# Attention with the softmax weights stationary and the values streaming, sums as a column of the values

## What was changed

The stationary operand becomes a 128-token block of `ph` or `pl`, and the values stream: for `ph` 130 columns (64 high, a column of ones, a column of zeros, 64 low), for `pl` 65 columns (64 high and the ones). The sums come out as column 64 of the accumulator, tokens on partitions; VectorE adds the two halves and divides at the end of each head. The value tiles get the two extra columns where they are made. After the last head TensorE transposes the outputs (32 blocks of 128x128, float32), and ScalarE and VectorE split them into two float16 parts. Scores and values alternate pair by pair, the values four pairs late.

```diff
+VW = 2 * DH + 2
+ONE = DH
-        vs = [m.sb(f"vs{i}", [P, NH, CK // P, 2 * DH], F16) for i in range(2)]
+        vs = [m.sb(f"vs{i}", [P, NH, CK // P, VW], F16) for i in range(2)]
...
+            for v in vs:
+                nc.gpsimd.memset(v[:, :, :, ONE:ONE + 1], 1.0).then_inc(unit_ready, 1)
+                nc.gpsimd.memset(v[:, :, :, ONE + 1:ONE + 2], 0.0).then_inc(unit_ready, 1)
...
-LAG = 1
+LAG = 4
...
             def end(h):
                 dve.wait_ge(pv_done, h * HP + HP + RING)
-                dve.wait_ge(o_out, h * 48 + 48)
-                nc.vector.tensor_copy(parts[:, 0, :], acc[:, 0, :]).then_inc(acc_read, 1)
-                nc.vector.tensor_copy(parts[:, 1, :], acc[:, 1, :]).then_inc(acc_read, 1)
...
+                for b in range(2):
+                    nc.vector.tensor_copy(av[:, 2 * b:2 * b + 2, :], acc[:, b, 0:2 * VW].rearrange("p (t c) -> p t c", c=VW)
+                                          ).then_inc(acc_read, 1)
+                dve.wait_ge(acc_read, h * 2 + 4)
+                nc.vector.tensor_tensor(osum[:, :, :], av[:, :, 0:DH], av[:, :, ONE + 2:VW], ALU.add).then_inc(sum_ready, 1)
+                nc.vector.reciprocal(rc[:, :], av[:, :, ONE]).then_inc(sum_ready, 1)
+                dve.wait_ge(sum_ready, h * 2 + 2)
+                nc.vector.tensor_tensor(o[:, :, bass.ds(h * DH, DH)], osum[:, :, :],
+                                        rc[:, :].unsqueeze(2).to_broadcast([P, TT, DH]), ALU.mult).then_inc(o_ready, 1)
...
-                    for e in range(2):
-                        nc.tensor.matmul(acc[:, 0, :], vs[:, 2 * s + e, :], ph[:, s % RING, e, :],
-                                         start=(s == 0 and e == 0), stop=False)
-
-                for s in step:
-                    for e in range(2):
-                        for c in range(2):
-                            to = slice(e * DH + c * 32, e * DH + (c + 1) * 32)
-                            nc.tensor.matmul(acc[to, 0, :], vs[:, 2 * s + e, c * 32:(c + 1) * 32],
-                                             pl[:, s % RING, e, :], start=False, stop=(s == HP - 1),
-                                             tile_position=(0, to.start))
-
-                for s in step:
-                    if s == 0:
-                        pe.wait_ge(acc_read, h * 2 + 2)
-                    for n, (p, half) in enumerate((p, half) for p in (ph, pl) for half in range(2)):
-                        last = nc.tensor.matmul(acc[n * 32:(n + 1) * 32, 1, :], ones[:, :], p[:, s % RING, half, :],
-                                                start=(s == 0), stop=(s == HP - 1), tile_position=(0, n * 32))
-                    last.then_inc(pv_done, 1)
+            def values(h, s):
+
+
+                if s % QP == 0:
+                    pe.wait_ge(v_in[s // QP], 16 * (h + 1))
+                pe.wait_ge(pl_ready, h * HP + s + 1 + RING)
+                for e in range(2):
+                    for t in range(TT):
+                        tok = slice(t * P, (t + 1) * P)
+                        first = s == 0 and e == 0 and t % 2 == 0
+                        if first:
+                            pe.wait_ge(acc_read, h * 2 + 1 + t // 2)
+                        nc.tensor.matmul(own_acc[t], ph[:, s % RING, e, tok], vs[:, 2 * s + e, :], start=first,
+                                         stop=False, skip_group_check=True)
+                        last = nc.tensor.matmul(own_acc[t][:, 0:ONE + 1], pl[:, s % RING, e, tok],
+                                                vs[:, 2 * s + e, 0:ONE + 1], start=False,
+                                                stop=(s == HP - 1 and e == 1), skip_group_check=True)
+                last.then_inc(pv_done, 1)
...
-                ahead, w = divmod(d, HS)
-                for s in range(SP * w, SP * (w + 1)):
-                    scores(h, ahead, s)
+                ahead, w = divmod(d, HP)
+                scores(h, ahead, w)
                 if d >= LAG:
                     values(h, d - LAG)
 
+            def turn(j):
+
+                pe.wait_ge(o_ready, 2 * j + 2)
+                if j >= 2:
+                    pe.wait_ge(ol_ready, j - 1)
+                for t in range(TT):
+                    last = nc.tensor.transpose(oT[j % 2][:, t * P:(t + 1) * P], o[:, t, j * P:(j + 1) * P], ident[:, :])
+                last.then_inc(oT_ready, 1)
```

More of the change, by code:

```diff
@@ L282, in context_keys_values @@
         th_ready, ts_ready, cs_ready = m.sem("th_ready"), m.sem("ts_ready"), m.sem("cs_ready")
-        made = m.sem("made")
+        made, unit_ready = m.sem("made"), m.sem("unit_ready")
         c_in = [m.sem(f"c_in{i}") for i in range(2)]
@@ L336, in chunk @@
                     store_weights(i, e, more)
-                at = g * CK if isinstance(g, int) else i * (2 * CK) + (2 - par) * CK
+                tile = CK // P * VW
+                at = g * tile if isinstance(g, int) else i * (2 * tile) + (2 - par) * tile
                 for js in (range(0, 6), range(6, 8)) if isinstance(g, int) and g == NCK - 1 else (range(0, 8),):
@@ L343, in chunk @@
                     kts = slice(js.start // 2, js.stop // 2)
-                    sp.dma_start(vd.rearrange("h p s -> p h s")[:, :, bass.ds(at + kts.start * P, len(js) // 2 * P)],
+                    sp.dma_start(vd.rearrange("h p s -> p h s")[:, :, bass.ds(at + kts.start * VW, len(js) // 2 * VW)],
                                  vs[par][:, :, kts, :].rearrange("p h t c -> p h (t c)")).then_inc(v_out[par], 16)
@@ L355, in _ @@
                 load_weights(0, e)
+            sp.wait_ge(unit_ready, 4)
             chunk(0, 0, None, (), True)
@@ L385, in chunk @@
                     kt, hs = n // 2, slice(n % 2 * 8, n % 2 * 8 + 8)
-                    nc.gpsimd.tensor_tensor(vs[par][:, hs, kt, DH:2 * DH],
+                    nc.gpsimd.tensor_tensor(vs[par][:, hs, kt, ONE + 2:VW],
                                             vf[:, n % 4, :].rearrange("p (h d) -> p h d", d=DH),
@@ L551 @@
 FULL = 4
-SUMS_AT, SCALE_AT, HIGH_AT, LOW_AT, CUT = 8, 14, 16, 18, 20
 EPS1, EPS2 = 1e-5, 1e-6
-LAG = 1
+LAG = 4
 HP = KT // 2
-SP = 4
-HS = HP // SP
 NST = 3
@@ L569, in act_highs, with attention @@
     return n // 8 * (8 - len(DVE_HI)) + sum(k not in DVE_HI for k in range(n % 8))
-def attention(nc, keep, x, q_dram, m_dram, mrow, m_out, kd, vd, sums, r_dram, bv, bo, n1w, wsplit, xs_dram):
+def attention(nc, keep, x, q_dram, m_dram, mrow, m_out, kd, vd, bv, bo, n1w, wsplit, xs_dram):
     with ExitStack() as ctx:
@@ L580, in attention @@
         k_one = m.sb("k_one", [P, S], F16)
-        vs = m.sb("vs", [P, KT, P], F16)
-        ones = m.sb("ones", [P, 32], F16)
+        vs = m.sb("vs", [P, KT, VW], F16)
         pf = m.sb("pf", [P, FULL, 2, T])
         ph, pl = (m.sb(n, [P, RING, 2, T], F16) for n in ("ph", "pl"))
-        parts = m.sb("parts", [P, 2, T])
+        av, osum, rc = m.sb("av", [P, TT, VW]), m.sb("osum", [P, TT, DH]), m.sb("rc", [P, TT])
         none = m.sb("none", [P, 2 * D], F16)
@@ L590, in attention @@
         both = [m.sb(n, [P, 2, TT]) for n in ("both_var", "both_sd", "both_rs", "both_tmp")]
+        bob = m.sb("bob", [P, D])
         oh, ol = (keep.big[0][:, i * 2 * WC:(i + 1) * 2 * WC].rearrange("p (j t) -> p j t", t=T) for i in range(2))
-        a0, a1, rb, bob = (keep.big[1][:, i * 2 * T:(i + 1) * 2 * T].bitcast(F32) for i in range(4))
-        dn = keep.big[1][:, 8 * T:8 * T + 64].bitcast(F32).rearrange("p (n c) -> p n c", c=8)
+        o = keep.big[1].bitcast(F32).rearrange("p (t n) -> p t n", t=TT)
         woh, wol = (k[:, 0:2 * WC].rearrange("p (j d) -> p j d", d=D) for k in (k_cur, k_one))
@@ L598, in attention @@
         acc = m.ps("acc", [P, 2, T])
+        own_acc = [acc[:, t // 2, t % 2 * VW:(t % 2 + 1) * VW] for t in range(TT)]
         yp = [st[:, t // 2, t % 2, :] for t in range(TT)]
+        oT = [st[:, 2, 0, :], st[:, 2, 1, :]]
         hT = [st[:, 2, 0, :], st[:, 2, 1, :], acc[:, 0, :], acc[:, 1, :]]
@@ L606, in attention @@
         st_ready, pf_ready, ph_ready, ph_own = (m.sem(n) for n in ("st_ready", "pf_ready", "ph_ready", "ph_own"))
-        pl_ready, pv_done, acc_read, o_out = (m.sem(n) for n in ("pl_ready", "pv_done", "acc_read", "o_out"))
-        dn_in, r_ready, r_out, rb_in = m.sem("dn_in"), m.sem("r_ready"), m.sem("r_out"), m.sem("rb_in")
+        pl_ready, pv_done, acc_read = (m.sem(n) for n in ("pl_ready", "pv_done", "acc_read"))
+        sum_ready, o_ready, oT_ready = m.sem("sum_ready"), m.sem("o_ready"), m.sem("oT_ready")
         own_dve, consts, vec_in, small_in = m.sem("own_dve"), m.sem("consts"), m.sem("vec_in"), m.sem("small_in")
-        s_ready, oh_ready, ol_ready, y_ready = m.sem("s_ready"), m.sem("oh_ready"), m.sem("ol_ready"), m.sem("y_ready")
+        oh_ready, ol_ready, y_ready = m.sem("oh_ready"), m.sem("ol_ready"), m.sem("y_ready")
         w_in, next_in, made, xs_ready = m.sem("w_in"), m.sem("next_in"), m.sem("made"), m.sem("xs_ready")
@@ L620, in attention @@
```

(134 more changed lines are left out.)

## What the kernel has to compute

```python
NH = 16; DM = 64
q = (scale * (Q @ Wq + bq)).reshape(bs, q_len, NH, DM)      # 512 tokens
k = (K @ Wk + bk).reshape(bs, kv_len, NH, DM)               # 8192 keys
v = (V @ Wv + bv).reshape(bs, kv_len, NH, DM)
a = softmax(einsum('nlhd,nshd->nhls', q, k), axis=-1)
o = einsum('nhls,nshd->nlhd', a, v).reshape(bs, q_len, NH * DM)
return o @ Wo + bo
```

## Baseline

| what | value |
|---|---|
| times of the three runs | 2517.41, 2518.72, 2515.10 us |
| profiled execution: span, first to last instruction | 2515.4 us (its own time is not recorded apart; the timed runs stand above) |
| mean granted TensorE clock, core 0 | 0.984 of full speed |
| PE busy | 2395.6 us (95%), 14111 matmuls |
| DVE busy | 1974.4 us (78%) |
| ACT busy | 1603.1 us (64%) |
| POOL busy | 672.5 us (27%) |
| DMA | 366.02 MB, mean 146 GB/s |

### Its profile

One profiled execution on the slowest core, in us unless ns is written; L12 is line 12 of the kernel. 1 busy time (PEld: TensorE's weight loads), 2 busy tenths in 40 slices (PEclk: granted clock), 3 DMA queues, 4 the chain that ended last, 5 costly groups with the idle time before them and its releaser, 6 DMA issues. The chain is left out here.

```text
span 2515.4 us, 39361 instructions
## 1 busy us (share of the span) xinstructions
PE 2395.6 (95%) x14111; PEld 1015.0 (40%) x14111; DVE 1974.4 (78%) x1972; ACT 1603.1 (64%) x1974; POOL 672.5 (27%) x461
## 2 busy tenths in 40 slices
PE   7999999999999799999999999999887878999999
PEld 3333333333333244444444444444332333444554
DVE  5777777777777788888888898888679994267996
ACT  5555555565555478777788777888375442137994
POOL 1455555555555400000000000000019990010001
PEclk9999999999999899999999999999999899999999
DMA  7245654455445593433433333333231005139994
GB/s 251 84 151 163 204 167 150 153 173 175 150 133 150 139 267 89 113 102 95 108 88 105 96 100 92 104 94 107 93 138 52 0 0 201 56 146 346 405 405 174
DMA packets 178205, 366.02 MB, mean 146 GB/s; under 512 B 19545, under 2 KB 90329, under 8 KB 174425
## 3 DMA queue, kind: packets, MB, share of 16 engines
q1 hardware_dynamic: 176610, 360.81, 45.1%
q0 software_dynamic: 1280, 4.20, 0.5%
q10 hardware_dynamic: 248, 0.15, 0.0%
HBM read 254.24 MB, written 106.68 MB: 143 GB/s over the span
## 5 line engine op out<-in xcount | busy, mean ns | idle before, releaser
L466 DVE TENSOR_REDUCE kv_mx<-kv_s 128x1024 f32 (+1 forms) x512 | 595.6, 1218 | 222.5 <-PE kv_s L502 222.5
L818 DVE TENSOR_TENSOR at_pl<-at_pf,at_ph 128x1024 f16<-128x1024 f32 x512 | 613.2, 1223 | 113.2 <-ACT at_ph L765 104.4
L771 ACT ACTIVATE at_pf<-at_st 128x1024 f32<-128x1024 f32 x512 | 497.3, 1025 | 187.2 <-PE at_st L939 182.2
L938 PE MATMUL at_st<-keep_big,at_k_cur 128*128 (+1 forms) x1024 | 390.5, 381 | 10.0 <-DMA keep_big<-q_dram 7.1
L939 PE MATMUL at_st<-keep_big,at_k_one 128*128 (+1 forms) x1024 | 388.9, 380 | 0.0
L765 ACT ACTIVATE at_ph<-at_pf 128x1024 f16<-128x1024 f32 x256 | 272.9, 1066 | 0.0
L1135 POOL MEMSET mamba_zero<- 128x2 f32 x1 | 0.1, 100 | 939.8 <-POOLq L60 939.8
L900 PE MATMUL at_acc<-at_ph,at_vs 128*128 128x512 f16 x1024 | 242.4, 379 | 2.9 <-DVE at_pl L818 2.8
L382 POOL TENSOR_TENSOR kv_ksl<-kv_kf,kv_ksh 128x512 f16<-128x512 f32 x128 | 148.0, 1156 | 246.4 <-ACT kv_ksh L410 246.4
L1049 PE MATMUL kv_kp<-first_ch,first_wkh 128*128 128x512 f16 x512 | 195.0, 381 | 4.2 <-DVEq L448 4.2
L407 ACT ACTIVATE kv_kf<-kv_kp,first_bks 128x512 f32<-128x512 f32 x128 | 87.4, 683 | 169.7 <-PE kv_kp L1049 169.7
(11 more groups left out here) (351 smaller groups left out, 3859.7 us busy)
## 6 DMA issues: line engine op xcount, KB each, us to landing
keep_big<-gate_up SPq DMA_DIRECT2D x17, 2048.0 KB, 13.1
at_vs<-vd SPq DMA_DIRECT2D x64, 512.0 KB, 3.9
at_k_cur<-kd SPq DMA_DIRECT2D x126, 256.0 KB, 3.8
vd<-kv_vs SPq DMA_DIRECT2D x15, 2048.0 KB, 7.7
kv_tf<-wpack SPq DMA_DIRECT2D x21, 1024.0 KB, 6.4
keep_big<-down SPq DMA_DIRECT2D x17, 1024.0 KB, 13.2
first_cf<-ctxT SPq DMA_DIRECT2D x16, 1024.0 KB, 12.9
ex_yg<-gate_up SPq DMA_DIRECT2D x8, 2048.0 KB, 13.4
```

The lines of the kernel that those rows point to most:

```text
L466: nc.vector.reduce_max(mx[:, bass.ds(g * (NH * TT) + 2 * (m - TT), 2)], s1[:, m % 3, :, :], AX.X).then_inc(s1_max, 1)
L771: nc.scalar.activation(pf[:, s % FULL, :, :], st[:, s % HP % NST, :, :], ACT.Exp, scale=SCORE).then_inc(pf_ready, 1)
L818: nc.vector.tensor_tensor(pl[:, s % RING, :, :], pf[:, s % FULL, :, :], ph[:, s % RING, :, :], ALU.subtract).then_inc(pl_ready, 1)
L938: nc.tensor.matmul(st[:, w % NST, e, :], k_cur[:, tile], qh[:, q], start=True, stop=False)
```

## Timing with the edit

The edit saved 3.3% of the run time.

The changed kernel takes 2433.03 us (median, 2431.23 to 2434.15) against 2516.95 us of the kernel before (median of four runs): a ratio of 0.9668, with a 95% interval of 0.9654 to 0.9681, so 84 us less. The profiled execution took 2432.78 us and spans 2431.1 us.

The account below looks back on a forecast made before the run. TensorE was taken to bound the attention before the change, VectorE after it. From 2517 us, 61 us saved in the pairs and 8 us added for transposes gave 2464 us, range 2430 to 2498.

Parts of the forecast that it names:

- TensorE needs 1.78 us a pair before and 1.54 after, the loads hidden behind the short streams: In the attention, TensorE's time a pair falls from 1.78 to 1.54 us, weight loads hiding behind 130- and 65-column streams.
- The danger named: Attention values on TensorE: loads do not hide behind short streams, a pair takes 1.96 us, kernel about 2617 us; chance 0.09.
- Then VectorE takes over, and rings and semaphores make 1.66 us of it: -61 us: In the attention, VectorE needs 1.54 us a pair; three nearly full engines, small rings and semaphores make it 1.66: -61 us.
- 32 transposes at the end cost 8 us: After the last head, 32 float32 transposes on TensorE's path, about 0.24 us each, add 8 us.
- What went through DRAM every two heads was off the path: In the attention, the traffic through DRAM every two heads held nothing up, so dropping it gives nothing more.
- The stage that makes the values does not move: The stage that makes the values only gets a stride of 130 for 128, so its time should not change.

## Afterwards

### Why the prediction was right, and which terms were mis-sized

The main cause: TensorE sets the time of the attention, and the change takes the softmax sums' own pass off it. That pass streamed 512 columns a pair (four 32-wide products side by side, about 0.22 us of 1.78 us). Making the weights stationary turns the sums into one column of the values, while the value columns stay about the same: 1536 before, with four 32-wide products side by side counted as one, and 8 x (130 + 65) = 1560 after. Two runs show it from both sides: the kernel before with the sums' products left out took 2437.4 us against the changed kernel's 2433.03, and the changed kernel with 520 more columns a pair (130 for the low parts too) took 2524.81 us, where the kernel before took 2518.14 beside it.

Point by point:

- *TensorE needs 1.78 us a pair before and 1.54 after, the loads hidden behind the short streams.* Right: 1.56 us. 130 and 65 columns with their loads take 0.0875 us together where 0.085 was forecast; the forecast's own streams of 0.055 and 0.027 us add up to 0.082, and the rounding up was not explained. That loads hide was read from 48 narrow products of the router that started 0.028 us apart, at a granted clock of 0.50 (2239.8 to 2241.1 us); here loads and streams ran at 1.00. The danger named, loads that do not hide (1.96 us a pair), did not come.
- *Then VectorE takes over, and rings and semaphores make 1.66 us of it: -61 us.* This step failed, and it is the largest error. VectorE's busy time had been read as 1.54 us a pair from durations that overlap the next one's start; back to back it needs 3.00 us for two pairs. TensorE keeps the pace at 1.56 us between the heads' ends. With VectorE's subtraction halved the changed kernel took 2414.28 us and a head 49.97 us, within 0.1 us of 32 x 1.56, so VectorE, 97% busy in the changed kernel, held nothing up between the heads' ends. It costs only at the head's end, where TensorE waits until the accumulator is copied: a head of the changed kernel takes 51.03 us, 51.03 - 49.97 = 1.06 us more. The mean is 51.03 / 32 = 1.59 us a pair, and fifteen heads, 56.83 us each before, give -87.0 us. The sixteenth, the first, gives under 1 us: of the 7 us that 32 pairs would save, TensorE in the changed kernel spends 6.2 us there waiting for the next head's keys, a wait that the kernel before does not have.
- *32 transposes at the end cost 8 us.* The sign was right, the size not: the stretch from the last head's copy to the next norm, with 24 of the 32 in it, grew by 3.3 us. The 0.24 us had been taken from transposes that ran at half the clock. TensorE's granted clock was 0.50, its 1.2 GHz level, in the 3.6 us of those, after 6.3 us of idle time, and 1.00, its 2.4 GHz level, in the new ones. The windows of the kernel before (columns: stretch, busy us of PE, PEld, DVE, ACT, POOL, then the granted clock):

```profile
1816.30:1819.90 3.60, 3.60 (x16) 3.22 (x16) 3.23 (x7) 2.07 (x3) 0.00 (x0) 0.50 0.00 0
```

and of the changed kernel, with one group of its four transposes from the timeline:

```profile
1703.20:1719.30 16.10, 16.10 (x88) 8.93 (x87) 5.38 (x8) 3.51 (x6) 0.00 (x0) 1.00 0.71 298
```

```profile
1706.48 0.60 PE L885 MATMUL at_st<-keep_ident,keep_big 128*128 128x128 f32 x4
```

Four transposes take 0.60 us with the last one's latency; alone, the pitch is (0.60 - 0.27) / 3 = 0.11 us.
- *What went through DRAM every two heads was off the path.* Right as far as the runs show it: the kernel before without the sums' products keeps all of it and still gains 80 us, and the changed kernel with 520 more columns a pair has none of it and gains nothing.
- *The stage that makes the values does not move.* Right: the attention's first score product starts at 868.4 us before and 868.8 after.

The two mis-sized terms, one a gain and one a cost, err the same way: 26 us too little gain in the pairs, 5 us too much cost at the end. That is the distance from 2464 to 2433 us. The time lies only 3 us above the low end of the range (2430 to 2498 us): the range was wide enough to take in the step on VectorE that failed.

The pair-by-pair schedule is no cause of the gain. Put into the kernel before it cost 120 us: some 82 us in longer pairs, as each change between 128-wide and 32-wide products takes 0.1 us, and some 31 us at the heads' ends, where TensorE waits 2.05 us for the copies. The changed kernel has products of one width only, so it pays nothing for alternating, and it saves the two changes that the kernel before made in every four pairs, about 0.05 us a pair. Its short products use up about as much: by 0.216 us for 512 columns the 1560 columns would take 0.66 us, and they take 0.70.

### What to carry to other kernels

A pass over data that TensorE only makes to sum it can ride as one more column of a product that streams anyway, if the data to be summed can be the stationary operand; count streamed columns before and after, and look whether a narrow product with its own load already runs somewhere in the trace. The pace of an engine that will come next is read from back-to-back starts, not from the sum of durations, and an engine that is 97% busy may still hold up nothing: halve its work and see. A price that is taken from a row elsewhere in the trace goes with that row's granted clock: a transpose came every 0.24 us at 0.50 and every 0.11 us at 1.00.

### What the runs showed of the hardware that was not expected

- A 128x128 float16 load hides behind a stream of 65 columns: in the changed kernel 130 and 65 columns, each with a load, take 0.0875 us, and with 130 columns for the low parts too a product takes 0.057 us, both at a granted clock of 1.00. The Trainium skill, page "TensorE: Matmul & The Clock Gate", section "Back-to-back issue gap", puts a sustained stream of loads and 128-column matmuls at about 81 ns each. The trace does not agree: it was 57 ns a product at 130 columns, and the measurement decides.
- A change between 128-wide and 32-wide products costs TensorE about 0.1 us each way: in the kernel before with scores and values alternating pair by pair it took 0.30 to 0.32 us from start to start instead of 0.216. The Trainium skill, page "TensorEngine Tiling (Array Packing)", section "Key Properties", says that changing the tiling mode drains TensorE; the trace is in line with that, as it shows the 0.1 us lost, but not what TensorE does in it.
- Float32 transposes of 128x128 took 421 ns each from start to modelled end at a granted clock of 0.50 (the kernel before, at the next norm) and 273 ns at 1.00 (the changed kernel, after the last head).
